# Vision-transformer layer on one core: the attention result turned by VectorE block transposes, a stacked projection, and a new order on the engines

## The diff under test

The results of `weigh` are turned on VectorE in blocks of 32x32 (`turn_o`, three calls an image, straight from PSUM), divided (`norm_attn`, the quotient in PSUM), split into a 16-wide high and a 16-wide low half that lie side by side in each block of 32 (`high_a` on ScalarE, `low_a` on VectorE), and turned back by one block transpose of 128 x 672 float16 (`turn_a`). A head's 32 rows then hold high over low, and `project_mm` runs over three groups of 128 rows, with the weights of each head stacked twice and in a high and a low version. TensorE's `turn_o` and `turn_a` and ScalarE's `o_copy` are gone. The projection weights come in 24 transfers instead of one (`WEIGHTS = 6 + 2 * HEADS` replaces the count of 7 that VectorE and TensorE wait for at the start), `BLOCKS = 7`, and the columns 196 to 223 of the two `weigh` banks are set to one once. The lists of TensorE, VectorE, ScalarE and GpSimd are in a new order, and VectorE's offsets are one image higher throughout.

```diff
-        proj_w = take(KC, 2, NKC, D, dt=F16)
+        proj_w = take(128, 2, 3, D, dt=F16)
...
-        oT = take(128, 3, G)
-        rden = take(T, 2, HEADS)
-        attn = take(T, 2, D)
-        aT = take(KC, 2, NKC * G, dt=F16)
+        o_turned = take(128, 3, BLOCKS, 32)
+        a_split = take(128, 3, BLOCKS, 32, dt=F16)
+        aT = take(128, 3, BLOCKS * 32, dt=F16)
...
+        a_den = W[:, 384:384 + 3 * BLOCKS].rearrange("p (g b) -> p g b", g=3)
+        attn = W[:, 0:3 * BLOCKS * HD].rearrange("p (g b e) -> p g b e", g=3, e=HD)
...
-                sp.dma_start(proj_raw, projW).then_inc(weights_in, 16)
+                for h in range(HEADS):
+                    g, q = divmod(h, 4)
+                    k, at = divmod(h * HD, KC)
+                    for half in range(2):
+                        sp.dma_start(proj_raw[32 * q + HD * half:32 * q + HD * (half + 1), g],
+                                     projW[at:at + HD, k]).then_inc(weights_in, 16)
...
-                add_rows(im, 5)
-                add_cols(im, 5)
+                sum_squares(im, 2)
+                add_rows(im, 3)
                 shift_normed_tokens(im, 1)
+                root_normed_tokens(im, 1)
+                add_cols(im, 3)
                 root_h1(im, -2)
-                root_normed_tokens(im, 1)
-                add_own(im, 5)
...
             @of_image
-            def o_copy(im, d, g):
-                wait(act, o_ready[g], im.upto(d))
-
-                wait(act, o_tokens, im.upto(d - 1))
-                act.copy(oT[:, g, :], o_bank(im.slot(d), g)[:, 0:G]).then_inc(o_out[g], 1)
-
-            @of_image
             def high_a(im, d):
-                high(W, aT, S_ACT / SS, aT_ready, [(proj_ready, im.upto(d - 1))], aT_high, im, d)
+                wait(act, attn_ready, im.upto(d))
+
+                wait(act, aT_ready, im.upto(d - 1))
+                act.activation(a_split[:, :, :, 0:HD], attn, ACT.Copy, scale=S_ACT / SS).then_inc(a_high, 1)
...
-                o_copy(im, -1, 2)
+                exps(im, -1, 10)
+                exps(im, -1, 11)
+                high_y(im, 1)
+                keys(im, 0, 1)
+                exps(im, 0, 0)
+                exps(im, 0, 1)
+                square_qk(im, 1, 0)
+                square_qk(im, 1, 1)
+                exps(im, 0, 2)
+                exps(im, 0, 3)
                 exps(im, 0, 4)
-                square_qk(im, 1, 0)
                 exps(im, 0, 5)
-                square_qk(im, 1, 1)
+                values(im, 1)
                 exps(im, 0, 6)
                 exps(im, 0, 7)
+                high_a(im, -1)
                 norm_h1(im, -2)
-                values(im, 1)
+                high_qk(im, 1, 0)
+                high_qk(im, 1, 1)
+                exps(im, 0, 8)
+                exps(im, 0, 9)
                 square_x(im, 3)
-                exps(im, 0, 8)
+                keys(im, 1, 0)
                 high_y2(im, -2)
-                high_qk(im, 1, 1)
-                exps(im, 0, 9)
-                high_qk(im, 1, 0)
-                o_copy(im, 0, 0)
-                high_a(im, -1)
-                exps(im, 0, 10)
-                exps(im, 0, 11)
-                keys(im, 1, 0)
-                o_copy(im, 0, 1)
-                exps(im, 1, 0)
-                exps(im, 1, 1)
-                high_y(im, 2)
-                keys(im, 1, 1)
-                exps(im, 1, 2)
-                exps(im, 1, 3)
...
             @of_image
+            def turn_o(im, d, g):
+                wait(dve, o_ready[g], im.upto(d))
+
+                wait(dve, attn_ready, im.upto(d - 1))
+                dve.transpose(o_turned[:, g].rearrange("p b e -> p (b e)"),
+                              o_bank(im.slot(d), g)[:, 0:BLOCKS * 32]).then_inc(o_out[g], 1)
+
+            @of_image
             def norm_attn(im, d):
-
-                wait(dve, o_tokens, im.upto(d))
-
-                wait(dve, aT_ready, im.upto(d - 1))
-                src = [t[0:T, 0:3 * 128].rearrange("p (h w) -> p h w", w=HW)
-                       for t in (W, o_bank(im.slot(d), 2))]
-                for j in range(2):
-                    last = dve.reciprocal(rden[:, j], src[j][:, :, HD])
-                last.then_inc(den_inv, 1)
+                for g in range(3):
+                    wait(dve, o_out[g], im.upto(d))
+
+                wait(dve, h1_ready, im.upto(d - 1))
+                dve.reciprocal(a_den, o_turned[:, :, :, HD]).then_inc(den_inv, 1)
                 wait(dve, den_inv, im.upto(d))
-                for j in range(2):
-                    last = dve.tensor_tensor(attn[:, j].rearrange("p (h e) -> p h e", e=HD), src[j][:, :, 0:HD],
-                                             rden[:, j].unsqueeze(2).to_broadcast([T, HEADS, HD]), ALU.mult)
-                last.then_inc(attn_ready, 1)
+                dve.tensor_tensor(attn, o_turned[:, :, :, 0:HD], a_den.unsqueeze(3).to_broadcast([128, 3, BLOCKS, HD]),
+                                  ALU.mult).then_inc(attn_ready, 1)
...
             @of_image
             def low_a(im, d):
-                low(W, aT, S_ACT / SS, aT_high, aT_split, im, d)
+                wait(dve, a_high, im.upto(d))
+                dve.scalar_tensor_tensor(a_split[:, :, :, HD:2 * HD], attn, S_ACT / SS, a_split[:, :, :, 0:HD],
+                                         ALU.mult, ALU.subtract).then_inc(a_low, 1)
+
+            @of_image
+            def turn_a(im, d):
+                wait(dve, a_low, im.upto(d))
+
+                wait(dve, proj_ready, im.upto(d - 1))
+                dve.transpose(aT.rearrange("p g t -> p (g t)"),
+                              a_split.rearrange("p g b e -> p (g b e)")).then_inc(aT_ready, 1)
...
-                low_y2(im, -2)
-                low_qk(im, 1, 1)
-                low_qk(im, 1, 0)
-                token_stats(im, 2)
-                queries(im, 1, 0)
-                tokens(im, 2)
-                stats_tokens(im, 2)
-                low_a(im, -1)
-                low_y(im, 2)
-                queries(im, 1, 1)
-                residual(im, -1)
-                stats_h1(im, -1)
-                sum_qk(im, 2, 0)
-                norm_attn(im, 0)
-                sum_qk(im, 2, 1)
-                root_qk(im, 2, 0)
...
-                root_qk(im, 2, 10)
-                norm_qk(im, 2, 1)
-                norm_qk(im, 2, 0)
+                low_qk(im, 2, 0)
+                low_qk(im, 2, 1)
+                token_stats(im, 3)
+                queries(im, 2, 0)
+                turn_a(im, 0)
+                tokens(im, 3)
+                low_y2(im, -1)
+                queries(im, 2, 1)
+                turn_o(im, 1, 1)
+                turn_o(im, 1, 0)
+                low_y(im, 3)
+                residual(im, 0)
+                stats_tokens(im, 3)
+                sum_qk(im, 3, 0)
+                sum_qk(im, 3, 1)
+                root_qk(im, 3, 0)
...
+                stats_h1(im, 0)
...
+                turn_o(im, 1, 2)
...
+                norm_attn(im, 1)
...
+                root_qk(im, 3, 10)
+                norm_qk(im, 3, 0)
+                norm_qk(im, 3, 1)
+                low_a(im, 1)
...
-                    wait(pe, attn_ready, im.upto(d - 1))
...
             @of_image
-            def turn_o(im, d):
-
-                wait(pe, o_out[2], im.upto(d))
-
-                wait(pe, h1_ready, im.upto(d - 1))
-                for j, dst in enumerate((W, o_bank(im.slot(d), 2))):
-                    for g in range(3):
-                        last = pe.transpose(dst[0:T, g * 128:(g + 1) * 128], oT[:, g, j * T:(j + 1) * T], ident[:, :])
-                last.then_inc(o_tokens, 1)
-
-            @of_image
-            def turn_a(im, d):
-                wait(pe, attn_ready, im.upto(d))
+            def project_mm(im, d):
+                wait(pe, aT_ready, im.upto(d))
 
                 wait(pe, y2T_split, im.upto(d - 1))
-                for k in range(NKC):
-                    for j in range(2):
-                        last = pe.transpose(W[0:KC, k * G + j * T:k * G + (j + 1) * T],
-                                            attn[:, j, k * KC:(k + 1) * KC], ident[0:T, 0:T])
-                last.then_inc(aT_ready, 1)
-
-            @of_image
-            def project_mm(im, d):
-                wait(pe, aT_split, im.upto(d))
                 for j in range(2):
-                    last = split_product(W[0:T, j * D:(j + 1) * D],
-                                         lambda a, k: aT[:, a, k * G + j * T:k * G + (j + 1) * T],
-                                         lambda b, k: proj_w[:, b, k], slice(0, D), NKC)
+                    pairs = [(g, b) for g in range(3) for b in range(2)]
+                    for n, (g, b) in enumerate(pairs):
+                        last = pe.matmul(W[0:T, j * D:(j + 1) * D], aT[:, g, j * T:(j + 1) * T], proj_w[:, b, g],
+                                         start=(n == 0), stop=(n == 5))
                 last.then_inc(proj_ready, 1)
 
             @of_image
...
```

(100 more changed lines are left out.)

## The program it belongs to

```python
# x: (64, 3, 224, 224) f32; 16x16 patches -> 196 tokens per image, dim 192, 12 heads of 16, 3 experts of 768
def tok(x, gamma, beta, W, b):
    xp = jnp.pad(x, ((0, 0), (0, 0), (8, 8), (8, 8)))
    x_cat = x + xp[:, :, :-16, :-16] + xp[:, :, :-16, 16:] + xp[:, :, 16:, 16:] + xp[:, :, 16:, :-16]
    t = patches(x_cat)                                   # (B, 196, 768)
    t = layernorm(t) * gamma + beta
    return jnp.einsum('bnp,dp->bnd', t, W) + b

def attn(x, qkv_weight, proj_weight):
    q, k, v = split_heads(x @ qkv_weight.T)              # 12 heads of 16
    q, k = layernorm(q) * 16 ** -0.5, layernorm(k)       # over the 16 of a head
    p = jax.nn.softmax(jnp.einsum('bhnd,bhmd->bhnm', q, k), axis=-1)
    o = jnp.einsum('bhnm,bhmd->bhnd', p, v)
    return o.transpose(0, 2, 1, 3).reshape(B, N, C) @ proj_weight.T

def ffn(x, Wg, W1, b1, W2, b2):                          # one expert per image, by its mean token
    scores = softmax(jnp.mean(x, axis=1) @ Wg.T)
    h = gelu(x @ W1[e] + b1[e], approximate=False)       # e: the best expert of the image
    return (h @ W2[e] + b2[e]) * scores[e]

h = tok(x, ...)
h = h + attn(layernorm(h), ...)
h = h + ffn(layernorm(h), ...)
```

## The kernel as it stood

| | |
|---|---|
| device time, median of 3 (lowest to highest) | 1509.61 us (1506.45 to 1511.24) |
| profiled execution: its own time, its span | 1511.42 us, 1509.6 us |
| TensorE busy (matmul) | 1427.9 us, 95% of the span |
| VectorE, ScalarE, GpSimd busy | 1116.1, 1063.7, 853.6 us |
| chain that ended last, by engine | TensorE 92%, GpSimd 3%, VectorE 2% |

### One profiled run, no edit

How to read it: one execution, slowest core, us unless ns; L and a number is a source line. 1 busy time by engine, 2 the same in 40 slices (tenths; PEclk the granted TensorE clock), 3 DMA queues, 4 the chain that set the end, 5 groups by cost and what they waited for, 6 DMA issues and landing times.

```text
span 1509.6 us, 45829 instructions
## 1 busy us (share of the span) xinstructions
PE 1427.9 (95%) x15528; PEld 1176.7 (78%) x15528; DVE 1116.1 (74%) x3327; ACT 1063.7 (70%) x2569; POOL 853.6 (57%) x914
## 2 busy tenths in 40 slices
PE   2799999999999999999999999999766999999998
PEld 2577777777777777777777777777545999999998
DVE  7377777777777777777777777776736777777777
ACT  0378888888888888888888888887633555555554
POOL 7778878878888888888888888872100000000000
PEclk7699999999999999999999999999857999999999
DMA  5422332332432332323323333320112233333332
GB/s 196 132 77 92 124 96 88 122 96 87 125 93 90 123 92 91 121 92 93 120 92 96 117 92 98 114 60 20 57 56 56 83 89 88 88 84 83 86 88 76
DMA packets 75920, 142.53 MB, mean 94 GB/s; under 512 B 10519, under 2 KB 58585, under 8 KB 75835
## 3 DMA queue, kind: packets, MB, share of 16 engines
q1 hardware_dynamic: 75868, 141.87, 30.8%
HBM read 109.72 MB, written 32.11 MB: 94 GB/s over the span
## 4 chain that ended last, share of the span: by engine, by line
PE 92%; POOL 3%; DVE 2%; ACT 1%; issue 1%; DMA 1%; SPq 0%; POOLq 0%; DVEq 0%; ACTq 0%
PE bank L1193 25%; PE bank L1219 17%; PE bank L1435 13%; PE bank L1320 10%; PE bank L1297 7%; PE bank L1280 5%; PE bank L1184 5%; PE bank L1332 3%; PE bank L1242 2%; PE bank L1364 2%; PE bank L1342 1%; PE bank L1230 1%; POOL arena L518 1%; POOL arena L537 1%; POOL arena L529 1%
## 5 line engine op out<-in xcount | busy, mean ns | idle before, releaser
L1193 PE MATMUL bank<-arena 128*128 128x196 f16 (+5 forms) x3200 | 433.1, 269 | 6.0 <-DVE arena L913 3.1
L681 ACT ACTIVATE arena<-bank 98x392 f32<-98x392 f32 x768 | 355.0, 499 | 108.4 <-PE bank L1297 108.4
L1193 PEld LDWEIGHTS bank<-arena 128*128 128x128 f16 (+3 forms) x3200 | 295.1, 108 | 95.9 <-issue 43.7
L1219 PE MATMUL bank<-arena 128*98 128x193 f32 x1536 | 276.7, 337 | 0.0
L1219 PEld LDWEIGHTS bank<-arena 128*98 128x98 f32 x1536 | 255.5, 170 | 2.5
L1435 PE MATMUL bank<-arena 128*98 128x192 f16 x2304 | 221.0, 246 | 0.0
L1435 PEld LDWEIGHTS bank<-arena 128*98 128x98 f16 x2304 | 198.8, 124 | 0.0
L518 POOL TENSOR_TENSOR arena<-arena 128x1260 f32<-128x1260 f32 x64 | 184.5, 2883 | 6.9 <-DMA arena<-in_own 6.9
L775 ACT ACTIVATE arena<-arena 128x392 f16<-128x392 f32 x192 | 101.8, 530 | 103.8 <-PE bank L1435 103.7
L537 POOL TENSOR_TENSOR arena<-arena 128x1176 f32<-128x1176 f32 x64 | 174.0, 2718 | 0.3
L1320 PE MATMUL bank<-arena 98*32 98x196 f32 x3072 | 157.7, 339 | 0.0
(11 more groups left out here) (120 smaller groups left out, 2350.7 us busy)
## 6 DMA issues: line engine op xcount, KB each, us to landing
arena<-in_opposite SPq DMA_DIRECT2D x64, 675.0 KB, 4.5
arena<-in_own SPq DMA_DIRECT2D x64, 588.0 KB, 5.6
h_scratch<-arena SPq DMA_DIRECT2D x64, 147.0 KB
arena<-h_scratch SPq DMA_DIRECT2D x64, 147.0 KB
out<-arena SPq DMA_DIRECT2D x64, 147.0 KB
y_scratch<-arena SPq DMA_DIRECT2D x128, 49.0 KB, 1.9
y_scratch<-arena SPq DMA_DIRECT2D x64, 98.0 KB, 2.1
arena<-y_scratch SPq DMA_DIRECT2D x64, 98.0 KB, 2.4
```

Source lines behind the costliest of these rows:

```text
L681: last = act.activation(prob[h], S[h % 2][0:T, 0:2 * G], ACT.Exp, scale=HD ** 0.5 / (S_QK * S_QK))
L1193: last = pe.matmul(dst, left(x_half, w_half, chunk, slice(0, rows)), right(x_half, w_half, chunk, slice(0, rows)), start=(n == 0), stop=(n ...
L1219: last = pe.matmul(X[0:T, j * (D + 1):(j + 1) * (D + 1)], xcat[s][:, c, j * T:(j + 1) * T], tok_full[:, c], start=(c == 0), stop=(c == CB ...
```

## On the chip

The kernel now needs 3.5% less time.

The changed kernel takes 1458.53 us (median of 4 runs, 1453.33 to 1459.47), beside 1510.42 us (median of 4) for the kernel before on the same chip: ratio 0.9646, 95% interval 0.9626 to 0.9665, so 3.5% faster. The profiled execution has a span of 1456.6 us.

A forecast was written before the change was run, and what follows sets the result against it. The prediction took TensorE alone to bound the kernel while images run: 1509.6 - 72 (turns removed) + 16 (stalls) + 1 (start) = 1455 us, range 1436 to 1490, faster by over 0.3% with chance 0.88.

The forecast's parts named there:

- TensorE as the bound of the old kernel: While images run, TensorE alone bounds, busy all 496.00 us; whatever leaves its list comes off the period if others keep up.
- The price of the block transposes: On VectorE, three 128 x 224 transposes and one 128 x 672: 0.35 and 0.8 us, 1.85 together an image.
- The rival: Block transposes cost twice the estimate and VectorE stalls TensorE: period 16.4 us, kernel 1530 us; chance of slower 0.09.
- The floor under the stalls: TensorE's period without 1.13 us of turns: 14.9 us, plus small stalls of 0.2 to 0.3 us an image, 16 in all.
- The ends: Start loses 1 to 2 us for 24 weight transfers; second stage unchanged.
- the sum of 1455 us: Whole kernel: 1509.6 less 72 for turns, plus 16 for stalls and 1 at the start.

## Review

### Why the prediction came out right, and which step of it did not

**Main cause.** The kernel is faster because TensorE's ten turns of the attention result, 1.13 us an image, are gone from an engine that was never idle in a stretch of 31 images (496.00 of 496 us). Leaving out five of these ten turns in the old kernel, 0.57 us of TensorE work, and changing nothing else gave 1479.97 us against 1512.25, ratio 0.9783 (0.9762 to 0.9804), without any new list. Leaving out 0.67 us of patch products instead gave 1479.39 us. Putting 2.1 us of patch products into each image of the new kernel cost 96 us. What the new order of the lists and ScalarE's three spared copies give by themselves was not tried.

**TensorE as the bound of the old kernel: right for this work, too broad as it was put.** The prediction said that whatever leaves TensorE's list comes off the period. Eight of the twelve projection matmuls, 0.75 us, left out of the old kernel gave 0.03 us a period and 0.5% in all (1505.03 us): they stood in the time that ScalarE and VectorE need to split the tokens, and a wait of 0.46 us took their place. The turns stood under no such wait.

**The price of the block transposes: nearly right.** They were estimated at 0.35 and 0.8 us and took 0.395 and 0.868. VectorE is busy for 427.90 of 496 us, 13.4 us of each period of 15.53, where 13.8 was forecast. The rival, transposes at twice the estimate and a period of 16.4 us, did not come.

**The floor under the stalls: the step that was mis-sized.** The prediction set a floor of 14.9 us of TensorE work a period and allowed 0.2 to 0.3 us of stalls above it, 16 us in all. The stalls came at the upper end: TensorE was idle for 9.65 us in 496, 0.30 us an image. The floor did not hold. The old period was 16.11 us, not 16.0 (the 496 us hold 30.8 images), so 14.98 was left, and TensorE was busy for 15.23 us of each new period. So the period fell from 16.11 to 15.53 us, by 0.58 where 1.13 us of work had left, and 0.55 us an image was given back, 32 us over 58 periods. Two loops of nearly equal length account for 0.32 us of it:

1. From the query-key product over ScalarE's squares, VectorE's roots and normalization and both halves back to TensorE's turn of queries and keys, 8.7 us; TensorE's own part, from there to the end of the next query-key product, fills the rest of the period. The change put 1.2 us of VectorE's turning and dividing among these roots and its order 0.9 us of statistics of h1; before, a reciprocal and a division (0.32 and 0.62 us) stood between the two sums.
2. Over GpSimd: its token roots at 602.34 us in the trace, its additions and other roots up to 615.93, then VectorE's copy of two gate sums, which ends at 615.96, the low halves of queries and keys, the token statistics, and GpSimd's next token roots at 617.83: 15.49 us.

The rows of this second loop, VectorE and GpSimd in the new kernel:

```profile
615.66 0.30 DVE L1051 COPY arena<-arena 128x2 f32 x1
615.87 1.32 DVE L964 SCALAR_TENSOR_TENSOR arena<-bank,arena 98x192 f16<-98x192 f32 x4
```
```profile
613.26 2.67 POOL L545 TENSOR_TENSOR arena<-arena 128x1176 f32<-128x1176 f32 x1
...
617.83 0.19 POOL L551 TENSOR_TENSOR arena<-arena 98x2 f32<-98x2 f32 x1 [1.90 <-DVE arena L895]
```

Shortening the first loop alone, by one Newton round (0.75 us), gave 1452.55 us; freeing the copy from GpSimd alone, by a reduce in its place, 1458.61; both together 1439.88 us and a period of 15.21 us, with TensorE busy again for 447.87 of 450 us. VectorE's load as such is not it: 0.7 us less of it outside the loops, by a narrower turn back, gave 1454.40 us.

The other 0.23 us of the 0.55 stays with both loops shortened. There 0.16 us of it is TensorE's own busy time, 15.14 us an image and not 14.98: the new order splits the patch products, which took 4.02 us in one piece and now take 2.14 twice, 0.26 more, while other pieces became a little shorter. That the split is what costs it was read from the traces, not tried.

**The ends: not foreseen, and they made up for it.** The prediction had 1 to 2 us lost at the start, for 24 weight transfers, and no word on the drain. The first image passed `residual` 7.9 us earlier, and the last five took 12.7 us less. The weight transfers did hold TensorE's products over the weights until 19.51 us, 14.33 before, but its first patch product began at 24.54 us instead of 38.43. For the start the traces show that GpSimd sums the squares of the first image before it takes up the second, where it had summed three images first; that this is the cause was not isolated, since the old GpSimd list beside the other new lists raised the period to 23.9 us (1983.63 us). For the drain, the old kernel's turns took 8.8 us over the five images (0.86 and 0.50 us a set in three of them, 1.49 and 0.86 at a lower granted clock in two). With half of them left out the old drain took 91.7 us and not 95.3, so all of them may be worth about 7 us, an estimate; the rest of the 12.7 stays open. Steady part 33 us instead of the forecast 51 (58 times 0.88), ends about 20 instead of about 4: that the sum of 1455 us met 1458.53 was luck, as two errors cancelled.

### What to carry to other kernels

An engine that is never idle names the bound, but a piece of its work is worth its length only where no wait of another engine lies under it: ask of each piece what else happens in that time. Before pricing what is taken off a full engine, close the loops over the others (product, squares, roots, halves, product) and sum them for the new lists; the next loop caps the gain. Reckon the full engine's own work anew for the new order too. Start and drain are stretches of their own, with their own clock and order, and belong in the sum.

### What the runs showed of the hardware

A float32 copy of 128 x 2 elements from SBUF to SBUF on VectorE waited for a running GpSimd addition: in the new kernel it lasted 0.30 us, with one Newton round less 1.42 us, and in both it ended 0.03 us after the addition. As a reduce over one element the same move took at most 0.146 us. The Trainium skill, page "SBUF — State Buffer", section "SBUF: two separate sides", says that a SBUF port pair shared by VectorE and GpSimd is held for a whole instruction, and that VectorE takes it for operations in a 2-port mode or, against a GpSimd operation that reads SBUF, with two SBUF inputs. The trace agrees in that the copy waited; its mode does not show in it.

A VectorE conversion of 128 x 1152 elements from float32 to float16, done once at the start, took 3.29 us in the old kernel, beside GpSimd's image sums, and 0.76 us in the new one, where GpSimd was idle:

```profile
25.40 3.29 DVE L859 TENSOR_SCALAR arena<-arena 128x1152 f16<-128x1152 f32 x1
```
```profile
32.38 0.76 DVE L862 TENSOR_SCALAR arena<-arena 128x1152 f16<-128x1152 f32 x1
```

VectorE's block transpose took 0.868 us for 672 float16 columns in SBUF and 0.201 us when narrowed to 32 of them, that is 1.04 ns for each column more; 224 float32 columns out of PSUM took 0.395 us. Unlike the copy, the one of 672 columns stayed between 0.867 and 0.879 us over all 64 images, with GpSimd at work beside it.
